# Row sums of the softmax: a third add per head on GpSimd, one group of ones-matmuls on TensorE in place of two

**Trace summary.** One profiled execution on the slowest core, in us unless ns is written; L12 is line 12 of the kernel. 1 busy time (PEld: TensorE's weight loads), 2 busy tenths in 40 slices (PEclk: granted clock), 3 DMA queues, 4 the chain that ended last, 5 costly groups with the idle time before them and its releaser, 6 DMA issues.

```text
span 1374.2 us, 16156 instructions
## 1 busy us (share of the span) xinstructions
PE 1251.5 (91%) x6080; PEld 817.2 (59%) x6080; DVE 713.7 (52%) x1142; ACT 411.9 (30%) x768; POOL 438.1 (32%) x407
## 2 busy tenths in 40 slices
PE   5889999999899888988988897897899999999998
PEld 4544565456465444645655464464478788788786
DVE  5676766666666555654654565554354422422312
ACT  3144334433324353322333232333322211111110
POOL 4046334633435465322334322345620100100000
PEclk9989999999999888986887798786799999999999
DMA  8423422232524333242222334332012000000000
GB/s 309 135 78 87 146 78 78 80 88 72 146 78 124 97 104 93 78 138 86 86 78 77 93 91 126 92 108 78 17 53 93 16 31 0 31 0 0 32 0 31
DMA packets 44760, 110.84 MB, mean 81 GB/s; under 512 B 6544, under 2 KB 12688, under 8 KB 38544
## 3 DMA queue, kind: packets, MB, share of 16 engines
q1 hardware_dynamic: 39840, 101.99, 24.5%
q0 software_dynamic: 2080, 6.82, 1.7%
q10 hardware_dynamic: 2768, 1.07, 0.4%
HBM read 71.58 MB, written 37.75 MB: 80 GB/s over the span
## 4 chain that ended last, share of the span: by engine, by line
PE 74%; DVE 11%; POOL 4%; DMA 4%; issue 3%; ACT 2%; ACTq 1%; DVEq 0%; SPq 0%; POOLq 0%
PE PS L637 14%; PE PS L639 14%; PE PS L638 14%; PE PS L759 10%; PE PS L745 10%; PE PS L728 9%; DVE P_sum L993 4%; POOL P_sum L441 2%; DMA stackQ<-m_row 2%; PE PS L731 2%; DVE m_cols L973 1%; PE PS L748 1%; ACT PT L560 1%; PE PS L662 1%; DVE stats L915 1%
## 5 line engine op out<-in xcount | busy, mean ns | idle before, releaser
L973 DVE TENSOR_REDUCE m_cols<-PS 128x1 f32<-128x512 f32 (+3 forms) x512 | 289.4, 588 | 218.7 <-PE PS L731 151.2
L560 ACT ACTIVATE PT<-PS 128x512 f32<-128x512 f32 (+3 forms) x512 | 252.7, 516 | 340.5 <-PE PS L748 199.0
L745 PE MATMUL PS<-stackQ,stackK 98*128 98x512 f32 (+3 forms) x512 | 248.2, 486 | 77.4 <-DMA stackQ<-m_row 25.8
L728 PE MATMUL PS<-stackK,stackQ 96*128 96x512 f32 (+3 forms) x512 | 238.1, 466 | 15.1 <-DVE m_cols L973 2.9
L745 PEld LDWEIGHTS PS<-stackQ,stackK 98*128 98x128 f32 x512 | 116.5, 228 | 206.1 <-ACT PT L560 85.0
L441 POOL TENSOR_TENSOR P_sum<-PT 128x512 f32<-128x512 f32 x128 | 159.6, 1276 | 80.4 <-ACT PT L560 80.2
L432 POOL TENSOR_TENSOR oTL<-P_sum,oTH 128x512 fp32r<-128x512 f32 x32 | 40.9, 1278 | 374.0 <-ACT oTH L536 374.0
L728 PEld LDWEIGHTS PS<-stackK,stackQ 96*128 96x128 f32 x512 | 117.9, 230 | 46.7 <-DVE m_cols L973 27.1
L1075 DVE CAST hidH<-hid 128x512 fp32r<-128x512 f32 x64 | 28.8, 450 | 222.9 <-ACT hid L609 220.2
L759 PE MATMUL PS<-PT,V 128*32 128x512 f32 (+3 forms) x1024 | 135.4, 606 | 0.0
L446 POOL TENSOR_TENSOR P_sum<-P_sum,PT 128x512 f32<-128x512 f32 (+1 forms) x128 | 124.8, 1005 | 7.2 <-ACT PT L560 3.5
(11 more groups left out here) (109 smaller groups left out, 1702.7 us busy)
## 6 DMA issues: line engine op xcount, KB each, us to landing
scratch<-stage SPq DMA_DIRECT2D x128, 256.0 KB, 2.3
stackQ<-scratch SPq DMA_DIRECT2D x32, 512.0 KB, 4.8
stackK<-scratch SPq DMA_DIRECT2D x32, 512.0 KB, 6.6
stackQ<-scratch SPq DMA_DIRECT2D x32, 256.0 KB, 5.4
stackK<-scratch SPq DMA_DIRECT2D x32, 256.0 KB, 6.9
PT<-wT SPq DMA_DIRECT2D x3, 1024.0 KB, 9.1
x_res<-x SPq DMA_DIRECT2D x1, 3072.0 KB, 13.3
out<-x_res SPq DMA_DIRECT2D x3, 1024.0 KB, 4.4
```

Of the source, the lines that this page charges most:

```text
L560: nc.scalar.activation(PT[:, (4 * k + h) % 8, q0:SEQ], PS[:, T_BANK + h % 2, q0:SEQ], ACT.Exp, scale=SCALE).then_inc(p_ready, 1)
L728: mm = nc.tensor.matmul(dst[:, 0:n], stackQ[0:STACK, par, h, q * P:(q + 1) * P], stackK[0:STACK, par, h, 0:n], start=True, stop=not cross)
L745: mm = nc.tensor.matmul(dst[:, q0:SEQ], stackK[0:STACK + 2, par, h, k * P:(k + 1) * P], stackQ[0:STACK + 2, par, h, q0:SEQ], start=True, s ...
L973: nc.vector.tensor_reduce(m_cols[:, h * KT + q:h * KT + q + 1], PS[:, S_BANK + q % 2, 0:keys(u, q)], AX.X, ALU.max).then_inc(s_done, 1)
```

**Timings so far.**

| what | us |
|---|---|
| median of 3 runs | 1386.9 (1380.7 to 1391.3) |
| profiled execution: its own time / span | 1376.3 / 1374.2 |
| PE busy | 1251.5 (91% of the span) |
| DVE busy | 713.7 (52%) |
| POOL busy | 438.1 (32%) |
| share of PE in the chain that ended last | 74% |
| one P_sum add, 128x512: k = 1 (L441), mean | 1.276 |
| reciprocal of the row sums (L993), mean | 3.352 |
| a cross unit: its k = 3 group of row sums (128 columns), 645.62 to the next matmul at 645.95 | 0.33 |

**Reference program.**

```python
# self-attention, 16 heads of 32, 4 batches (the ring of 4 repeats the same keys)
scores  = einsum('bhsd,bhtd->bhst', q, k) / sqrt(32)
new_exp = exp(scores - max(scores))
output  = einsum('bhst,bhtd->bhsd', new_exp, v) / sum(new_exp)
# cross-attention: 512 queries, causal, so key t serves queries from t on
scores = where(causal, qh @ khT / sqrt(32), lowest)
out    = softmax(scores) @ vh
```

**Change tried.** GpSimd adds the probabilities of key tile 3 into P_sum as well, four further adds per unit, and the row sums take P_sum alone. ScalarE waits for these adds before it overwrites the slots in the next unit. Where a unit splits three or more raw tiles, the third and later ones stand behind the new adds.

```diff
-ADDS = 2 * HPG
+ADDS = 3 * HPG
...
                 else:
                     if h == 0:
-                        pool.wait_ge(p_added, ADDS * u + HPG)
+                        pool.wait_ge(p_added, ADDS * u + (k - 1) * HPG)
                     q0 = queries(u, k)
-                    pool.tensor_tensor(P_sum[:, h, q0:SEQ], P_sum[:, h, q0:SEQ], PT[:, h, q0:SEQ],
+                    probabilities = PT[:, (4 * k + h) % 8, q0:SEQ]
+                    pool.tensor_tensor(P_sum[:, h, q0:SEQ], P_sum[:, h, q0:SEQ], probabilities,
                                        ALU.add).then_inc(p_added, 1)
...
                 for h in range(HPG):
                     add_probabilities(u, 2, h)
+                for h in range(HPG):
+                    add_probabilities(u, 3, h)
                 for n in raws[2:]:
                     low_raw(n)
...
                 elif k == 0 and u:
                     act.wait_ge(p_added, ADDS * (u - 1) + HPG + h + 1)
+                elif k == 1 and u:
+                    act.wait_ge(p_added, ADDS * (u - 1) + 2 * HPG + h + 1)
...
             def sum_rows(u):
-                q0 = queries(u, KT - 1)
                 pe.wait_ge(p_added, ADDS * (u + 1))
-                four_heads(R_BANK, 0, lambda h: ones[:, :], lambda h: P_sum[:, h, :], True, False)
-                four_heads(R_BANK, q0, lambda h: ones[:, :], lambda h: PT[:, 4 + h, q0:SEQ],
-                           False, True).then_inc(p_used, 1)
+                four_heads(R_BANK, 0, lambda h: ones[:, :], lambda h: P_sum[:, h, :], True, True).then_inc(p_used, 1)
```

**Outcome.** Change in run time: +2.2%.

The changed kernel takes 1416.1 us (median of 10 runs, 1409.1 to 1422.9) against 1385.6 us for the kernel before (10 runs): 30.5 us more, a ratio of 1.0217 with a 95% interval of 1.0186 to 1.0248. The profiled execution of the changed kernel took 1407.2 us, with a span of 1404.9 us against 1374.2.

A forecast was written before the change was run, and what follows sets the result against it. TensorE, almost gapless in self-attention, was taken to bound the kernel, held up by GpSimd's last adds. From 1386.9 us, +14 (plain units), +8 (raw splits) and -3 (cross) made +19, plus 5 for clock: 1411 us, range 1395 to 1434.

The forecast's parts named there:

- the last adds on GpSimd: Self units: GpSimd's four added adds end near 347.2 us, after TensorE is ready at 345.35, so the row sums wait.
- The wait in a plain self unit: Before the row sums, TensorE waits about 1.9 us and saves about 1.0 us, losing 0.9 us per unit.
- The loop through the reciprocal, the division and the low half of K: Delay passes behind the row sums to the next unit's adds: 1.2 us on each of 12 plain self units, 14 us.
- the surcharge of 0.3 us: Plain self units: the delay going round into the next unit's adds raises the loss from 0.9 to 1.2 us each.
- The units with raw splits: Four self units where GpSimd also splits raw weights: later adds, 2.5 us lost in one, about 2 us each, 8 us.
- The clock: Self units: the new 1.9 us gap may halve TensorE's clock in some, about 2.5 us each, some 5 us on average.
- The cross units: Adds 128 wide end well before the row sums; TensorE gains 0.33 us in 16 units, some already idle: -3 us.
- The strongest way to the other side: Delayed row sums only use up the next unit's pauses, savings remain: 1366 us; chance of over 1% faster 0.04.

**Why the prediction was right.**

Units 0 to 15 are self-attention and 16 to 31 cross-attention. In units 12 to 15 GpSimd also splits raw weights into a high and a low half; units 0 to 11 are called plain. A mean clock of 1.00 is 2.4 GHz, a clock of 0.50 the lower level, 1.2 GHz.

**The cause.** The forecast named the last adds on GpSimd as the new end of the wait ahead of the row sums, and that is what happens. With the four further adds made into a tile aside that nothing waits for, the kernel took 1385.6 us, 0.9963 of the kernel before (0.9917 to 1.0009); with the same adds waited for and both groups of row sums kept, it took 1442.1 us, a ratio of 1.0411. In the 13 self units from 3 to 15 (of 16) those two differ by 50.8 us. The changed kernel takes 17.0 us less there than the second of them: its second group of row sums is gone (about 12 us), and its mean clock is 0.93 in place of 0.91. The main cause of the 30.5 us is therefore TensorE's wait for the last add of key tile 3: 39.6 us in 16 waits, one in each self unit, against a saving of about 0.9 us in each.

**The sum in units 3 to 15.** The new waits there are 34.2 us. In place of two groups of row sums, 1.86 us from their start to the next matmul, one takes 1.00 us: 13 times 0.86 us saved, 11.2 us. All other waits of TensorE there go from 24.9 to 23.7 us, 1.2 us less. That leaves 21.8 us. With the pause filled by matmuls that do nothing useful, the same stretch is 8.5 us shorter. The gain lies in the units where the changed kernel's clock had fallen: units 3, 6, 7 and 10 had full clock in both and agree within 0.03 us each, units 4, 5, 8 and 9 (0.93 to 0.96) gain 1.1 to 1.5 us each. So the 8.5 us are the share of the granted clock; 21.8 + 8.5 = 30.3 us, against 30.9 us measured. Each of these is one execution.

**The wait in a plain self unit.** The forecast set it at 1.9 us by adding 5.0 us to the end of the third key tile's adds. It was 1.8 to 2.8 us in units 0 to 11, 2.09 us on average. Right, and slightly small. A part of it is that single adds are longer where a layer norm runs on VectorE at the same time (up to 1.445 us in place of 1.27): in unit 4, which waits 2.78 us, the eight adds take 10.50 us in place of 10.1.

**The loop through the reciprocal, the division and the low half of K.** The forecast charged 1.2 us for each of 12 plain units, 14 us: 0.9 us of wait less the saved group, and 0.3 us more because a later division makes the next unit's adds later. The path is as forecast: the chain that ended last now goes from the row sums over the reciprocal, the division, the low half of K, scores and an exponential to GpSimd's adds and back to the row sums, and GpSimd's share of it rose from 4% to 18%. Up to the start of the low-half split of unit 11's output the changed kernel is 19.2 us longer. Of that, 4.9 us are clock in units 3 to 11 (what filling the pause gave back there; units 0 to 2 were not compared), which leaves 14.3 us. The size of the term was right, but not for its reason. The wait of 2.09 us less the 0.86 us saved is already 1.2 us per unit, so the surcharge of 0.3 us was made up by a wait 0.2 us longer and a saving 0.1 us smaller than forecast; that the loop adds anything to them, the runs don't show. That is luck in the size. The delay was passed on in full, since TensorE's other waits hardly shrank.

**The units with raw splits.** The forecast took 2 us for each of four, 8 us. Units 12 to 15 lost 13.3 us (138.7 against 125.4): 4.2, 1.5, 4.7 and 2.8 us. The waits were 4.85, 3.14, 4.67 and 1.97 us: less 0.86 us each they make 11.2 us, a wait of 2.0 us for a DMA that stood there before is gone, and filling the pause gave back 3.6 us of clock, 12.8 us together. The term had been read from unit 15 alone (it splits weights, not contexts), as 2.5 us; unit 15 did lose 2.8. But it was taken for all four and rounded down to 2. The same reading in unit 14 of the kernel before, where the third tile's adds start at 492.90 us and the row sums at 498.31, gives a wait of 4.6 us, and it was 4.67. This step is about 5 us short.

**The clock.** Forecast: some 5 us on average, from some units at about 2.5 us each. Measured: 4.9 us in the plain units 3 to 11, and another 3.6 us in units 12 to 15, where the forecast had none. The 4.9 us come from four units at 1.1 to 1.5 us each, less 0.4 us in a fifth, so again the sum was met better than its parts. In one unit TensorE was busy 0.02 of 2 us ahead of the row sums, then the granted clock was 0.78 and 0.50 (1.2 GHz in place of 2.4), and the projection of K behind it ran at 0.43 us per matmul in place of 0.23. With the pause filled it ran at 0.23 again. The Trainium skill, "TensorE: Matmul & The Clock Gate", section "What's actually happening", says that the gate sets the rate by how busy TensorE has been lately, with 1.2 GHz as its cold level. The trace agrees, though not every such pause lowered the clock: units 3, 6, 7 and 10 waited 1.85 to 2.18 us and kept 1.00.

**The cross units.** Forecast: 3 us gained, from 0.33 us in 16 units less what is idle anyway, and no wait for the adds. This is the step most in error, and it does not show in the sum. From unit 15's mark (where GpSimd starts to split that unit's output) to the end the profiled execution is 1.8 us shorter, all of it in the cross units. But this is made of a loss of 6.0 us in unit 26 (32.76 us at a clock of 0.60, against 26.71 at 0.82), a gain of 6.0 us in unit 19 (30.19 against 36.14 us), and about 2 us gained in the others. The loss in unit 26 stands in all three traces with the change in the cross units and in none of the three without. The gain in unit 19 stands in the changed kernel's trace alone, the other five have 36.1 to 37.0 us, so it is not the change's doing: the 1.8 us are luck. The last three units also wait for the adds, 2.5 us in all; in two of them GpSimd splits raw weights besides. With the change in the cross units alone the kernel took 1389.8 us, a ratio of 1.0015 (0.9970 to 1.0060), which shows neither a gain nor a loss.

**The total.** The forecast was 1411 us, 24 us over before; it is 1416.1 us, 30.5 us over. In the profiled executions it is 19.2 us to unit 11, 13.3 in units 12 to 15 and -1.8 behind them, 30.7 us; the forecast had 14 + 5, 8 and -3. The units with raw splits are 5.3 us of the difference, and the cross units 1.2 us, by the luck just named. The strongest way to the other side, that the waits only use up pauses that the next unit has anyway, did not come about: in units 3 to 15 TensorE's other waits went from 24.9 to 23.7 us only, while the new one added 34.2 us.

**What to carry to other kernels.**

Where one engine's work is handed to another that sits idle, what counts is not the sum of busy time but which operand is ready last: GpSimd idled for more than half of the kernel, and still its last add, at the end of eight in a row that take 10.1 us, stood right ahead of TensorE's row sums. Moving 1.0 us of matmuls to 5.0 us of adds pays only if the last of them ends before TensorE gets there, as in most of the cross units, where these adds are 128 wide. A pause of some 2 us in a busy stretch of TensorE can cost more than its length, since the matmuls behind it may run at half the clock: 8.5 us in 13 units here.

**What was not expected of the hardware.**

**A filled pause was cheaper than an idle one.** Matmuls of no use ahead of the wait (7 per self unit, 14 in three of them) shortened 13 units by 8.5 us. For the whole kernel a gain is not shown: 1414.7 us against 1416.1, and one of the filled units (unit 2) still ran at a mean clock of 0.81.

**One group of row sums less in the cross units went with a slower unit.** Unit 26 took 32.7 to 32.8 us at a clock of 0.60 in the three traces with one group and 26.7 to 27.0 us at 0.82 in the three with two. The cause is open.

**Equal pauses do not have equal effects.** With both groups kept behind the wait, TensorE paused for 2.26 us in unit 9 and the projection of K ran on at 0.23 us per matmul; in the changed kernel it paused for 2.29 us in the same unit and ran at 0.43. The rows are of the kernel with both groups:

```profile
378.87 1.07 PE L764 MATMUL PS<-P_sum,ones 128*32 128x512 f32 x8 [2.26 <-POOL P_sum L447]
...
381.06 0.39 PE L643 MATMUL PS<-xTL,WH 128*128 128x512 f32 x1
381.29 0.39 PE L644 MATMUL PS<-xTH,WL 128*128 128x512 f32 x1
```

**GpSimd and VectorE slow each other.** The normalization on VectorE now meets adds of GpSimd. Its 32 operations of one form took 525 to 546 ns in the kernel before; the slowest now takes 1485 ns (duration min/median/max of the changed kernel):

```profile
L938 DVE TENSOR_SCALAR PT<-x_res,mv,rstd x32: 525/537/1485, 85.6 to 954.2; 128x512 f32<-128x512 f32 x32
```

The pair around 321 us took 2.14 us together, while adds of GpSimd ran, seven of them in 9.24 us, 1.32 us each:

```profile
315.18 9.24 POOL L447 TENSOR_TENSOR P_sum<-P_sum,PT 128x512 f32<-128x512 f32 x7
...
321.16 2.14 DVE L938 TENSOR_SCALAR PT<-x_res,mv,rstd 128x512 f32<-128x512 f32 x2
```

VectorE is busy for 5.0 us more in all (718.7 against 713.7), and with the adds made into a tile that nothing waits for, 7.5 us more (721.2) at no cost in time. The Trainium skill, "GPSIMD Engine Reference", section "1. Specifications", states that GpSimd's SBUF interfaces are shared with VectorE, with contention for VectorE's instructions in a 2-port performance mode or with two SBUF inputs. The trace agrees that the two slow each other; which of the two conditions holds here no run shows.
